# Window attention on eight cores: scores of two heads in 64-row tiles, softmax divided after the value product, biases on a row of ones

## Chip, cores and metric

One Trainium2 chip, all eight cores, the same program on each with its own image of the batch. The metric is the device time in microseconds of the slowest core.

## The reference, cut to what matters

Four layers act on `x` of shape (8, 16, 16, 192), float32: an attention block (L0), a bottleneck (L1), a Fourier mixer (L2), and a second attention block (L3). The change touches the two attention blocks, which have this form (12 heads of 16 channels, windows of 14 x 14 in an image padded to 28 x 28, so four windows with 196, 28, 28 and 4 real positions):

```python
xn = layernorm(x) * ln1_g + ln1_b                       # then padded with zeros, cut in windows
q, k, v = split_heads(xn @ qkv_w + qkv_b)               # 196 positions a window
attn = (q * 16 ** -0.5) @ k.T                           # 196 x 196 a head
attn = attn + rel_h[:, :, :, None] + rel_w[:, :, None]  # einsum of q with rel_pos_h, rel_pos_w
attn = softmax(attn)
out = (attn @ v) @ proj_w + proj_b
x = x + out                                             # windows put back, padding cut off
x = x + gelu(layernorm(x) @ mlp_w1 + mlp_b1) @ mlp_w2 + mlp_b2
```

## The kernel before

Each core holds one image: 256 tokens by 192 channels, in two tiles of 128 tokens. All engines run programs of their own, written out in order by hand; semaphores join them. An attention block has three parts.

The front (`front_pe`, `front_dve`, `front_act`): normed tokens are turned to channels by tokens (`xnT`, two halves of 96 channels), and query, key and value products follow. `q_img` holds for each head 124 rows: 96 channels of its half, of which a mask keeps the head's 16 with the scale, and 28 rows with the head's relative terms by row and column. `k_win` holds the keys of the same half with a one-hot pattern in its last 28 rows, so one product gives scores with relative terms. The relative terms are made token by token (L450) and turned by `turned` (L483): the first heads in the front, the last heads between the first scores. Biases are added when a product is copied out of PSUM (L821, L826, L717, L721, L738).

The attention loop goes over 16 units (`UNIT_ORDER`): twelve full ones (one head, two tiles of 112 queries against 196 keys), three of border queries (four heads in column tiles of 32), one for the corner. At step s TensorE makes the scores of unit s (L516, L527, L520) and turns the probabilities of unit s - 3 (L542). VectorE takes maxima (L772), inverts sums (L765) and normalises (L778). ScalarE takes exponentials with their sums (L853), and copies turned probabilities out (L359), a few by VectorE. Output products follow in groups of four heads, a quad (`outputs_full` L562, `outputs_border` L576, `outputs_corner` L588), with `v_win`, whose columns 16 to 31 of a head are ones. `save_outputs` copies a quad's outputs (L748), `projection` (L595) multiplies them, and VectorE adds the result to the residual (L795).

The MLP part follows (L655, L648). `keep_warm` (L167) issues products of no use where TensorE would stand. SyncE issues the weights' transfers in the order of use (L172); it waits for a zeroing (L379) ahead of the relative positions. GpSimd fills padded keys and values (L373), gathers windows (L397), masks the queries of four heads (L387), and copies border queries (L407, L411).

## Time and profile before

| | |
|---|---|
| median of 3 runs | 137.21 us (137.15 to 137.35) |
| profiled execution | 137.28 us |
| its span, slowest core | 135.5 us (all cores 134.1 to 135.5) |
| TensorE busy | 128.3 us, 95% |
| VectorE, ScalarE, GpSimd busy | 73.1, 78.3, 23.4 us |
| DMA moved | 6.66 MB |

The span reaches from the first to the last instruction of a core; the time has some 1.8 us around it. A busy time is a sum over instructions; a matmul's own duration reaches to the modelled end of its pass through the array, so that several overlap, and the chain of waits shows better how fast they follow one another. Fp32 matmuls appear as two instructions each.

### The profile page before, as it was taken

The numbers are of one execution on the slowest core, as the hardware profiler recorded it, in microseconds if no ns is written. First come the engines' busy times: TensorE is split into PE (matmuls) and PEld (weight loads), VectorE is DVE, ScalarE is ACT, GpSimd is POOL, SyncE is SP. The second block draws the span as 40 slices with busy tenths as digits, with TensorE's granted clock in tenths as the row PEclk, the third lists the DMA queues.
The fourth block names the chain that finished last, engine by engine and source line by source line (L and its number), as shares of the span: only waits on it lengthen the run. The fifth ranks groups of instructions, "written<-read, shape, count | busy, mean of one in ns | idle before, by whom it ended". The sixth has DMA issues, their size and how long they took to land.

```text
span 135.5 us, 3426 instructions; the slowest of 8 cores (134.1 to 135.5 us)
## 1 busy us (share of the span) xinstructions
PE 128.3 (95%) x1344; PEld 105.8 (78%) x1344; DVE 73.1 (54%) x239; ACT 78.3 (58%) x235; POOL 23.4 (17%) x52
## 2 busy tenths in 40 slices
PE   6999999999999979998999999999989999998992
PEld 6987977576868869996778897888766767787991
DVE  6511867997877570044301471558898797473002
ACT  4557088599669337261526018639689696816420
POOL 8026400100000059307200003600010000003000
PEclk9999999999999999999999999999999999999999
DMA  4659940000007860398100000000000000000001
GB/s 93 144 91 105 219 126 9 5 0 0 5 0 139 209 189 15 63 192 230 37 0 5 0 0 0 5 0 5 0 7 0 0 5 0 5 0 0 5 0 58
DMA packets 5544, 6.66 MB, mean 49 GB/s; under 512 B 552, under 2 KB 4264, under 8 KB 5528
## 3 DMA queue, kind: packets, MB, share of 16 engines
q1 hardware_dynamic: 5384, 6.34, 21.9%
q8 instruction: 11, 0.18, 0.5%
q10 hardware_dynamic: 144, 0.10, 0.3%
q14 instruction: 5, 0.04, 0.1%
HBM read 6.24 MB, written 0.20 MB: 47 GB/s over the span
## 4 chain that ended last, share of the span: by engine, by line
PE 82%; DVE 14%; issue 1%; POOL 1%; POOLq 0%
PE ps L167 12%; PE ps L542 10%; PE ps L516 10%; PE ps L655 8%; PE ps L434 6%; PE ps L483 6%; PE ps L648 5%; PE ps L562 4%; PE ps L595 3%; DVE neg_max L772 2%; PE ps L527 2%; DVE probs L778 2%; DVE q_img L731 2%; DVE x_n L224 2%; PE ps L450 2%; PE ps L460 2%
## 5 line engine op out<-in xcount | busy, mean ns | idle before, releaser
L853 ACT ACTIVATE probs<-ps,neg_max 112x196 f32<-112x196 f32 (+1 forms) x62 | 26.2, 438 | 9.1 <-DVE neg_max L772 8.8
L167 PE MATMUL ps<-idle_operand 128*128 128x128 f32 x166 | 24.2, 301 | 1.1 <-DVE idle_operand L1157 1.1
L167 PEld LDWEIGHTS ps<-idle_operand 128*128 128x128 f32 x166 | 22.7, 215 | 1.7 <-DVE idle_operand L1157 1.1
L772 DVE TENSOR_REDUCE neg_max<-ps 112x2 f32<-112x392 f32 (+2 forms) x32 | 17.4, 549 | 5.1 <-PE ps L516 2.9
L516 PE MATMUL ps<-L_k_win,q_img 124*112 124x196 f32 x96 | 19.8, 335 | 0.4 <-issue 0.4
L542 PE MATMUL ps<-constants_and_vectors,probs 112*98 112x112 f32 (+1 forms) x124 | 18.1, 270 | 1.1 <-DVE probs L778 1.1
L542 PEld LDWEIGHTS ps<-constants_and_vectors,probs 112*98 112x98 f32 (+1 forms) x124 | 11.8, 127 | 7.3 <-DVE probs L778 4.7
L778 DVE TENSOR_SCALAR probs<-probs,inv 112x196 f32<-112x196 f32 (+1 forms) x62 | 17.0, 316 | 0.1
L516 PEld LDWEIGHTS ps<-L_k_win,q_img 124*112 124x112 f32 x96 | 14.8, 176 | 2.4 <-issue 2.4
L853 ACT ACTIVATION_READ_ACCUMULATOR probs<-ps,neg_max 112x1 f32 (+1 forms) x62 | 13.3, 215 | 0.0
L359 ACT COPY probsT<-ps 98x448 f32<-98x448 f32 (+1 forms) x24 | 13.2, 556 | 0.2
L177 ACT ACT_TABLE_LOAD x9 | 11.5, 1283 | 1.3 <-PEq L1226 1.2
L655 PE MATMUL ps<-xnT,L_w 96*128 96x256 f32 x48 | 11.8, 382 | 0.0
L806 DVE TENSOR_TENSOR x_res<-x_res,ps 128x192 f32<-128x192 f32 x4 | 1.4, 349 | 17.9 <-PE ps L648 17.9
L863 ACT ACTIVATE hT<-ps,constants_and_vectors 128x256 f32<-128x256 f32 x12 | 5.7, 472 | 7.4 <-PE ps L655 7.4
L420 POOL TENSOR_TENSOR x_res<-x_res,vectors_along_channels 128x192 f32<-128x192 f32 x4 | 2.4, 590 | 43.9 <-DVE x_n L224 43.9
L655 PEld LDWEIGHTS ps<-xnT,L_w 96*128 96x128 f32 x48 | 8.8, 190 | 1.2 <-ACT xnT L236 0.3
L205 ACT ACTIVATE L_ln_std<-L_ln_moments,epsilon 128x1 f32<-128x1 f32 x8 | 2.4, 295 | 11.8 <-DVE L_ln_moments L200 11.8
L648 PE MATMUL ps<-L_w,hT 128*128 128x192 f32 x48 | 9.1, 326 | 0.0
L648 PEld LDWEIGHTS ps<-L_w,hT 128*128 128x128 f32 x48 | 8.3, 190 | 0.4
L838 ACT COPY q_img<-ps 28x512 f32<-28x512 f32 x8 | 4.6, 576 | 6.8 <-PE ps L483 6.6
L236 ACT ACTIVATE xnT<-ps,constants_and_vectors 96x256 f32<-96x256 f32 x5 | 2.8, 561 | 9.1 <-PE ps L230 9.1
(108 smaller groups left out, 185.9 us busy)
## 6 DMA issues: line engine op xcount, KB each, us to landing
L_w<-in_L_conv_mlp_w SPq DMA_DIRECT2D x4, 576.0 KB, 8.6
L_w_qkv<-in_L_conv_qkv_w SPq DMA_DIRECT2D x2, 432.0 KB, 6.6
L_w_proj<-in_L_proj SPq DMA_DIRECT2D x2, 288.0 KB, 6.5
vectors_along_channels<-in_along SPq DMA_DIRECT2D x1, 384.0 KB, 5.0
L_k_win<-in_key_onehot SPq DMA_DIRECT2D x4, 85.8 KB
L_rel_pos<-in_L_rel_pos SPq DMA_DIRECT2D x12, 24.5 KB, 2.2
dft<-in_dft SPq DMA_DIRECT2D x1, 288.0 KB, 5.8
idft<-in_idft SPq DMA_DIRECT2D x1, 288.0 KB, 6.6
```

Of the source, the lines that this page charges most:

```text
L167: nc.tensor.matmul(ps[:, bank, 0:128], idle[:, :], idle[:, :], start=True, stop=True)
L177: nc.scalar.activation(unused[:, n:n + 1], epsilon[:, 0:1], function)
L359: copy(dst, PT[u][:, 0:cols]).then_inc(pt_saved[by_vector(u)], 1)
L434: mm = nc.tensor.matmul(ps[0:CH, bank, 0:TOK], w_qkv[:, k, at:at + CH], xnT[:, k, :], start=k == 0, stop=k == 1)
L483: mm = nc.tensor.matmul(dst, rel_tok[m][:, b, heads, :].rearrange("p e k -> p (e k)"), ident, start=m == 0 and b == 0, stop=m == 1 and b = ...
L516: mm = nc.tensor.matmul(S[bank][0:QHALF, t, :], q_img[:, n, QHALF * t:QHALF * t + QHALF], k_win[:, n // HH, 0, :], start=True, stop=True, ...
L542: mm = nc.tensor.transpose(PT[u][:, at:at + q], probs[0:q, u % RING, t, HALF * k:HALF * k + HALF], start[0:q, 0:q])
L648: return nc.tensor.matmul(ps[:, Y_BANKS[t], 0:C], hT[:, f, 128 * t:128 * t + 128], w2[:, f, :], start=f == 0, stop=f == FT - 1)
L655: mm = nc.tensor.matmul(ps[:, H_BANKS[f % 3], 0:TOK], w1[:, k, 128 * f:128 * f + 128], xnT[:, k, :], start=k == 0, stop=k == 1)
L772: nc.vector.tensor_reduce(neg_max[0:q, s % RING, 0:n], S[s % 3][0:q, 0:n, :], AXX, ALU.max, negate=True).then_inc(max_done, 1)
L778: nm = nc.vector.tensor_scalar(probs[0:q, p % RING, t, :], probs[0:q, p % RING, t, :], inv[0:q, p % RING, t:t + 1], None, ALU.mult)
L853: ex = nc.scalar.activation(probs[0:q, s % RING, t, :], S[s % 3][0:q, t, :], ACT.Exp, bias=neg_max[0:q, s % RING, t:t + 1], accum_out=sums ...
```

## The change

Queries and keys get 64 rows a head pair instead of 124 a head: 32 channels (two heads, one masked away) and 32 rows of relative terms with the one-hot pattern. Two heads lie at rows 0 to 63 and 64 to 127 of `q_pair` and `k_pair`, and their scores are issued in turn, in 64-row tiles with a PSUM bank each. The loop goes over eight pairs of units (`PAIRS`); the border queries and corners are two of the pairs. The maxima stay; the exponentials no longer give sums, and nothing normalises the probabilities. The ones columns of `v_win` make the sums in rows 16 to 31 of each head's outputs, and VectorE copies them over all 32 rows (a shuffle), inverts them and multiplies the outputs (`save_outputs_dve`), after the last maxima. Biases come in as a row of ones in `xnT` and `x_win` against a bias row in the weights. VectorE adds masked queries and relative terms in one instruction per head pair (`queries_dve`) and places keys; GpSimd copies border keys. Relative terms are turned in 32 products instead of 16: 8 in the front, then behind the first scores 8 for the other parity of heads (`turned_outer`) and 16 of half width for the inner heads (`turned_inner`). `k_pair` and `v_win` are shared by both blocks, and the one-hot pattern is loaded once in six pieces. A PE wait for ones, and bank numbers, change with it.

```diff
-                        for t in range(n):
-                            nm = nc.vector.tensor_scalar(probs[0:q, p % RING, t, :], probs[0:q, p % RING, t, :],
-                                                         inv[0:q, p % RING, t:t + 1], None, ALU.mult)
...
-                                                      accum_out=sums[0:q, s % RING, t:t + 1])
...
+PAIRS = [("full", 0, 0), ("full", 1, 0), ("full", 0, 2), ("full", 1, 2), ("borders", None, None), ("full", 0, 1),
+         ("last_borders", None, None), ("full", 1, 1)]
+UNIT_ORDER = [pair for pair in PAIRS for _ in range(2)]
...
+Q_ORDER = [(0, 0), (1, 0), (0, 1), (0, 2), (1, 2), (1, 1)]
...
+SUMS_OVER_ALL = [HD + n % HD for n in range(2 * HD)]
+SAVED_BY_VECTOR = (1, 3, 5, 7, 9, 11)
 RING = 8
...
+        kv_loads = [(k_pair[32 * q:32 * q + 32, slot, :, :], a["key_onehot"])
+                    for q, slot in ((1, 0), (3, 0), (0, 2), (2, 2), (1, 1), (3, 1))]
...
+            qkv_loads = [(w_qkv[:, 0, :], a[f"{L}_qkv"][0:CH + 1]), (w_qkv[0:CH, 1, :], a[f"{L}_qkv"][CH + 1:])]
+            rel_loads = [(rel_pos[HD * e:HD * e + HD, :, REL_COLUMN[e], :], a[f"{L}_rel_pos"]) for e in range(8)]
...
+            def s_bank(u):
+                return (u + 2) % 4
...
+            S = [ps[:, b, 0:2 * KEYS].rearrange("p (t k) -> p t k", t=2) for b in range(4)]
+            PT = [ps[0:HALF, (4, 6)[u % 2], :] for u in range(UNITS)]
+            O_BANKS = (5, 7, 5)
...
+            def border_keys_pool(pool):
...
+                for q, slots in ((0, slice(0, 2)), (2, slice(0, 2)), (1, slice(2, 3)), (3, slice(2, 3))):
+                    for w in (1, 2, 3):
+                        ry, rz = real[w]
+                        rows = slice(32 * q, 32 * q + 32)
+                        dst = k_pair[rows, slots, w, 0:REAL[w]].rearrange("c s (y z) -> c s y z", z=rz.stop - rz.start)
+                        nc.gpsimd.tensor_copy(dst, k_img[rows, 0:slots.stop - slots.start, ry, rz]
+                                              ).then_inc(k_border, 1)
...
+                for banks, at, done in ((Q_BANKS, 0, q_product), (K_BANKS, 256, k_product)):
+                    for part in range(2):
+                        for k in range(2):
+                            mm = nc.tensor.matmul(ps[:, banks[part], 0:TOK],
+                                                  w_qkv[0:CH + 1 - k, k, at + 128 * part:at + 128 * part + 128],
+                                                  xnT[0:CH + 1 - k, k, :], start=k == 0, stop=k == 1)
+                        mm.then_inc(done, 1)
...
+                turned_outer(pe, 0)
...
+            def turned_inner(pe):
+                first_part = [ident.rearrange("p (j g z) -> p j g z", g=2, z=SIDE)[:, :, 0, :],
+                              ident.rearrange("p (j y g) -> p j y g", g=2, y=SIDE)[:, :, :, 0]]
+                for par in range(2):
+                    for m in range(2):
+                        for b in range(PARTS):
+                            dst = ps[:, TURN_BANKS[2], TOK * par:TOK * par + TOK].rearrange("r (y z) -> r y z", z=SIDE)
+                            dst = dst[:, 4 * b:4 * b + 4, :] if m == 0 else \
+                                dst[:, :, 4 * b:4 * b + 4].rearrange("r y j -> r j y")
+                            mm = nc.tensor.matmul(dst, rel_tok[m][:, b, par, 0:4, :].rearrange("p e k -> p (e k)"),
+                                                  first_part[m], start=m == 0 and b == 0,
+                                                  stop=m == 1 and b == PARTS - 1, skip_group_check=True)
+                mm.then_inc(rel_turned[2], 1)
+            def scores(pe, pair):
+                kind, par, slot = PAIRS[pair]
+                if pair == 0:
+                    pe.wait_ge(k_placed, 4)
                     pe.wait_ge(kv_loaded, 16 * len(kv_loads))
+                if pair == 1:
+                    pe.wait_ge(v_saved, 4)
+                if kind == "full":
+                    pe.wait_ge(q_ready, Q_ORDER.index((par, slot)) + 1)
+                else:
+                    pe.wait_ge(k_border, 12)
+                    pe.wait_ge(cols_ready, 3)
+                if pair >= 2:
+                    pe.wait_ge(exp_done, 2 * pair - 2)
+                for t in range(2):
+                    for at in range(2):
+                        bank, rows = s_bank(2 * pair + at), rows_in(at)
+                        if kind == "full":
+                            mm = nc.tensor.matmul(S[bank][0:QHALF, t, :],
+                                                  q_pair[rows, par, slot, QHALF * t:QHALF * t + QHALF],
+                                                  k_pair[rows, slot, 0, :], start=True, stop=True, skip_group_check=True)
+                            continue
+                        if kind == "last_borders" and t == 1:
+                            for n in range(3):
...
+            def transposes(pe, u):
+                pe.wait_ge(exp_done, u + 1)
...
+                scores(pe, 0)
+                turned_outer(pe, 1)
+                turned_inner(pe)
+                for pair in range(1, len(PAIRS)):
+                    scores(pe, pair)
+                    transposes(pe, 2 * pair - 2)
+                    transposes(pe, 2 * pair - 1)
+                    if pair == 3:
...
+                    if pair == 6:
+                        for quad in range(2):
                             outputs_border(pe, quad).then_inc(pv_done, 1)
...
+                outputs_corner(pe).then_inc(corner_done, 1)
+                pe.wait_ge(proj_loaded, 16 * len(proj_loads))
+                for quad in range(2):
+                    pe.wait_ge(o_saved, quad + 1)
+                    projection(pe, 0, [quad])
+                outputs_border(pe, 2)
+                outputs_full(pe, 2).then_inc(pv_done, 1)
                 pe.wait_ge(corner_saved, 1)
...
+            def place_keys_dve(dve, q, slots):
...
+                nc.vector.tensor_copy(dst, src).then_inc(k_placed, 1)
+            def queries_dve(dve, n):
...
+                at = TOK * par if inner else TOK * slot
+                dve.wait_ge(rel_turned[2 if inner else par], 1)
+                nc.vector.scalar_tensor_tensor(q_pair[:, par, slot, :].rearrange("c (y z) -> c y z", z=SIDE),
+                                               qT[:, :, slot % 2, :], q_mask(2 * inner + par),
+                                               ps[:, bank, at:at + TOK].rearrange("c (y z) -> c y z", z=SIDE),
+                                               ALU.mult, ALU.add).then_inc(q_ready, 1)
...
+            def save_outputs_dve(dve, quad):
+                dve.wait_ge(pv_done, quad + 1)
+                nc.vector.stream_shuffle(inv[:, quad, :], ps[:, O_BANKS[quad], 0:TOK], SUMS_OVER_ALL).then_inc(sums_spread, 1)
+                dve.wait_ge(sums_spread, quad + 1)
+                nc.vector.reciprocal(inv[:, quad, :], inv[:, quad, :]).then_inc(sums_inverted, 1)
+                dve.wait_ge(sums_inverted, quad + 1)
+                nc.vector.tensor_tensor(oT[:, quad, :], ps[:, O_BANKS[quad], 0:TOK], inv[:, quad, :], ALU.mult
+                                        ).then_inc(o_saved, 1)
+            def invert_corner_dve(dve):
                 dve.wait_ge(corner_done, 1)
+                nc.vector.stream_shuffle(corner_inv[:, :], corner, SUMS_OVER_ALL).then_inc(corner_spread, 1)
+                dve.wait_ge(corner_spread, 1)
...
+                for pair in range(len(PAIRS)):
+                    maxima_dve(dve, 2 * pair)
+                    maxima_dve(dve, 2 * pair + 1)
+                    if 2 * pair + 1 < len(Q_ORDER):
+                        queries_dve(dve, 2 * pair + 1)
+                    if 2 * pair + 2 < len(Q_ORDER):
+                        queries_dve(dve, 2 * pair + 2)
...
+                    if pair == 7:
+                        save_outputs_dve(dve, 0)
+                        save_outputs_dve(dve, 1)
...
+                invert_corner_dve(dve)
+                save_corner_dve(dve, slice(0, QUADS - 1))
+                save_outputs_dve(dve, QUADS - 1)
+                save_corner_dve(dve, slice(QUADS - 1, QUADS))
...
+            def exponentials_act(act, u):
...
+                for t in range(2):
+                    ex = nc.scalar.activation(probs[0:rows, u % RING, t, :], S[s_bank(u)][0:rows, t, :], ACT.Exp,
+                                              bias=neg_max[0:rows, u % RING, t:t + 1])
+                ex.then_inc(exp_done, 1)
...
+                for pair in range(len(PAIRS)):
+                    for u in (2 * pair - 2, 2 * pair - 1):
+                        exponentials_act(act, u + 2)
+                        if u >= 0 and not by_vector(u):
+                            save_pt(nc.scalar.copy, act, u)
...
+                sp.wait_ge(A0["rel_pos_zeroed"], 2)
...
+                waits.append((kv_loaded, issue(sp, kv_loads, kv_loaded)))
```

## Rows read from the trace of the kernel before

**Rows 1.** The page: granted clock by slice, and the chain's shares by engine.

```profile
PEclk9999999999999999999999999999999999999999
...
PE 82%; DVE 14%; issue 1%; POOL 1%; POOLq 0%
```

**Rows 2.** One stretch, engines' busy time, clock, DMA share, GB/s.

```profile
91.06:119.42 28.36, 27.61 (x386) 21.15 (x387) 22.24 (x76) 22.45 (x81) 0.90 (x3) 1.00 0.01 3
```

**Rows 3.** The chain in order of time: start, us, what.

```profile
11.71 1.30 PE ps L450 x64
...
15.35 1.79 PE ps L483 x16
...
17.91 2.20 PE ps L516 x12
20.11 1.02 PE ps L483 x8
...
29.01 0.67 PE ps L516 x4
...
30.28 0.80 PE ps L527 x16
31.08 0.52 PE ps L542 x4
31.60 0.80 PE ps L562 x16
...
33.26 0.39 PE ps L576 x32
...
40.19 0.33 PE ps L595 x2
...
42.44 0.90 PE ps L542 x8
...
50.56 2.83 PE ps L655 x12
```

**Rows 4.** Weight loads by shape: line, names, shapes, count, busy us, mean ns.

```profile
L483 PEld LDWEIGHTS ps<-constants_and_vectors,rel_by_token_rows 128*128 128x128 f32 x16 | 2.0, 192 | 0.0
...
L483 PEld LDWEIGHTS ps<-constants_and_vectors,rel_by_token_rows 128*64 128x64 f32 x16 | 1.7, 136 | 0.5 <-issue 0.5
```

**Rows 5.** ScalarE in order of time: start, us, instruction.

```profile
34.99 0.42 ACT L853 ACTIVATE probs<-ps,neg_max 128x196 f32<-128x196 f32 x1 [1.27 <-DVE neg_max L772]
35.31 0.19 ACT L853 ACTIVATION_READ_ACCUMULATOR probs<-ps,neg_max 128x1 f32 x1
35.40 0.41 ACT L853 ACTIVATE probs<-ps,neg_max 128x196 f32<-128x196 f32 x1
...
35.80 0.53 ACT L359 COPY probsT<-ps 98x448 f32<-98x448 f32 x1
```

**Rows 6.** VectorE in order of time, two maxima merged.

```profile
19.08 1.04 DVE L772 TENSOR_REDUCE neg_max<-ps 112x2 f32<-112x392 f32 x2
```

**Rows 7.** VectorE by shape.

```profile
L765 DVE RECIPROCAL inv<-sums 112x2 f32<-112x2 f32 x24 | 3.9, 161 | 1.2 <-ACT probs L853 1.0
...
L748 DVE COPY oT<-ps 128x256 f32<-128x256 f32 x4 | 1.7, 422 | 2.1 <-PE ps L562 2.1
...
L765 DVE RECIPROCAL inv<-sums 128x1 f32<-128x1 f32 x2 | 0.3, 154 | 0.0
```

**Rows 8.** The chain at the attention's end.

```profile
46.27 0.37 DVE x_res L795
```

**Rows 9.** SyncE's issue in order of time, then issues until 10 us with KB and landing.

```profile
1.66 0.43 SPq L172 DMA_DIRECT2D L_w_qkv<-in_L_conv_qkv_w  x1
...
L_w_qkv<-in_L_conv_qkv_w SPq DMA_DIRECT2D x1, 432.0 KB, 5.0
...
vectors_along_channels<-in_along SPq DMA_DIRECT2D x1, 96.0 KB, 6.5
```

**Rows 10.** TensorE's longest waits: total us, times, longest.

```profile
PE ps L230 <- DVE x_n L224: 1.9, 5, 0.5
```

More of the change, by code:

```diff
@@ L540, in transposes @@
                     for k in range(2):
-                        at = {"full": 2 * QHALF * k + QHALF * t, "edge": 256 * t + 128 * k, "corner": 128 * k}[kind]
+                        at = 2 * QHALF * k + QHALF * t if is_full else 256 * t + 128 * k
                         mm = nc.tensor.transpose(PT[u][:, at:at + q], probs[0:q, u % RING, t, HALF * k:HALF * k + HALF],
@@ L632, in attention_pe @@
+                transposes(pe, UNITS - 2)
+                transposes(pe, UNITS - 1)
+                outputs_corner(pe).then_inc(corner_done, 1)
[5 more added lines that the diff above has]
+                outputs_full(pe, 2).then_inc(pv_done, 1)
                 pe.wait_ge(corner_saved, 1)
-                projection(pe, 1, range(last))
+                projection(pe, 1, range(2))
@@ L696, in front_dve, with q_mask @@
+            def q_mask(n):
+                return constants("q_masks")[:, n:n + 1]
             def front_dve(dve):
@@ L703, in front_dve @@
                     N1.normalise_dve(dve, t)
+                if first:
+                    for tile in (xnT, x_win):
+                        nc.vector.memset(tile[CH:CH + 1, 0, :], 1.0).then_inc(ones_set, 1)
+                    nc.vector.memset(rel_tok[1][:, :, :, :, :], 0.0).then_inc(rel_zeroed[1], 1)
                 dve.wait_ge(start_loaded, 16)
                 N1.save_dve(dve)
+                dve.wait_ge(k_saved, 2)
+                for q, slots in ((0, slice(0, 2)), (2, slice(0, 2)), (1, slice(2, 3)), (3, slice(2, 3))):
+                    place_keys_dve(dve, q, slots)
@@ L744, in attention_block, with maxima_dve @@
-            OUTPUTS_AT = [max(FULL_END[quad], BORDER[quad]) + 7 for quad in range(QUADS)]
-            def save_outputs(copy, eng, quad):
-                eng.wait_ge(pv_done, quad + 1)
-                copy(oT[:, quad, :], ps[:, 5, 0:TOK]).then_inc(o_saved, 1)
-            def save_corner(dve, quads):
-                dve.wait_ge(corner_done, 1)
+                queries_dve(dve, 0)
+            def maxima_dve(dve, u):
+                rows = QHALF if UNIT_ORDER[u][0] == "full" else 128
+                dve.wait_ge(s_ready, u + 1)
+                nc.vector.tensor_reduce(neg_max[0:rows, u % RING, :], S[s_bank(u)][0:rows, :, :], AXX, ALU.max,
+                                        negate=True).then_inc(max_done, 1)
@@ L827, in front_act @@
-                ev.then_inc(k_saved[0], 1)
+                for part in range(2):
+                    act.wait_ge(q_product, part + 1)
+                    nc.scalar.copy(qT[:, :, part, :], ps[:, Q_BANKS[part], 0:TOK].rearrange("c (y z) -> c y z", z=SIDE)
+                                   ).then_inc(q_saved, 1)
+                for part in range(2):
+                    act.wait_ge(k_product, part + 1)
+                    nc.scalar.copy(kT[:, part, :], ps[:, K_BANKS[part], 0:TOK]).then_inc(k_saved, 1)
@@ new lines, in front_act @@
+                nc.scalar.copy(v_win[:, 0:2, :, 0:HD],
+                               ps[0:HALF, V_BANKS[0], 0:2 * C].rearrange("k (t h d) -> k t h d", t=2, d=HD)
+                               ).then_inc(v_saved, 1)
+                act.wait_ge(v_product, 2)
+                act.wait_ge(values_filled, 4)
+                for w in range(1, WINDOWS):
+                    rows = slice(32 * (w - 1), 32 * (w - 1) + REAL[w])
+                    nc.scalar.copy(v_win[0:REAL[w], w + 1, :, 0:HD],
+                                   ps[rows, V_BANKS[1], 0:C].rearrange("k (h d) -> k h d", d=HD)).then_inc(v_saved, 1)
@@ new lines, in exponentials_act @@
+            def exponentials_act(act, u):
+                rows = QHALF if UNIT_ORDER[u][0] == "full" else 128
+                act.wait_ge(max_done, u + 1)
+                if u >= RING:
+                    act.wait_ge(t_done, u + 1 - RING)
+                for t in range(2):
+                    ex = nc.scalar.activation(probs[0:rows, u % RING, t, :], S[s_bank(u)][0:rows, t, :], ACT.Exp,
+                                              bias=neg_max[0:rows, u % RING, t:t + 1])
+                ex.then_inc(exp_done, 1)
@@ L1194, in layout @@
         proj = np.zeros((4, 32, QUADS, C), np.float32)
-        proj[:, 0:HD] = a[f"{L}_conv_proj_w"].reshape(QUADS, 4, HD, C).transpose(1, 2, 0, 3)
+        of_head = a[f"{L}_conv_proj_w"].reshape(HEADS, HD, C)
+        for quad, heads in enumerate(QUAD_HEADS):
+            for j, head in enumerate(heads):
+                proj[j, 0:HD, quad] = of_head[head]
         proj[0, HD, 0] = a[f"{L}_conv_proj_b"]
```

559 lines of the change are left out of this document (202 added, 357 removed).

## Prediction

> **What bounds the kernel now.** First the page: the chain of waits lies on TensorE for 82% of the span, and its granted clock is full (2.4 GHz) in every slice [rows 1]. Then the stretches: block 3's attention, from 91.06 to 119.42 us, has TensorE busy 27.6 of 28.4 us, VectorE 22.2 and ScalarE 22.5 [rows 2]; block 0's runs from 17.91 to 46.27, the same length [rows 3, 8]. So I work out one block and count it twice, and ask what TensorE has to do and where it will newly wait. Last the pieces of the chain: they give TensorE's real pace, where the duration of one matmul is a latency [rows 3]. The profiled execution took 137.28 us with a span of 135.5; the median of the runs is 137.21, so a change of the span is added to 137.2. A change under 0.2% (0.27 us) can't be told from none here.
>
> **TensorE's list.** A head's scores cost 0.67 us (4 instructions of 196 columns), twelve heads 8.0. In 64-row tiles two heads stream side by side. No row shows row tiles. Column tiles are shown: 16 instructions of the same 196 columns take 0.80 us where untiled they would take 2.7 [rows 3], so they overlap 3.4 fold out of 4. A pair of heads thus lies between 0.67 (full overlap) and 1.34 (none). I take 0.67, the column tiles being the nearest row. A change of tile shape costs: four transposes take 0.45 within the run of eight and 0.52 behind tiled work; the tiled 0.80 stands against 0.67 for as many columns a tile [rows 3]. So 0.12 a change, two changes a pair. A pair's scores are 0.8, its eight transposes 0.9 + 0.12 = 1.0. The two border pairs, in eight tiles, are 0.8 each too, for three border units of 0.8 [rows 3] and a corner unit with a third of their matmuls or less, which I put at 0.3.
> The Trainium skill, TensorEngine Tiling (Array Packing), Key Properties, says that tiles work in parallel and that a change of mode drains the array. By its Theoretical Speedup a pair is 0.67; fully serial it would be 1.34. The 0.12 us of the rows is what a change costs here.
>
> Relative terms stream 112 columns for 84: 1.30 becomes 1.73, +0.43. Turning them was 8 matmuls in the front (1.79) and two groups of 1.02. Now it is 8 in the front, 8 for the other parity (1.79), and 16 for the inner heads: 32 instructions that stream 64 columns but load 128 columns of weights. By columns streamed that is 32 x 0.056 = 1.8 us; by weights it is 32 x 0.112 = 3.6 (the pace of the 16 with 128 of both [rows 3]). The loads' own rows, 192 ns for 128 columns and 136 for 64 [rows 4], give 0.875 ns a column, 0.112 for 128, so I take 3.6; 1.8 is the lower end.
>
> What differs in the stage: before, 8.0 + 2.7 (borders and corner) + 2.05 (turning) + 7.4 (15.5 units of transposes at 0.48) = 20.2 us; after, 8 pairs x 0.8 + 8 x 1.0 + 5.4 = 19.8. Output, corner and projection products stay. TensorE's list hardly shrinks: what the tiles save the turning takes.
>
> **The other engines.** ScalarE loses the accumulator reads: an exponential hands over after 0.32 us (34.99 to 35.31) instead of 0.41 (to 35.40), so 0.65 a unit; a copy of turned probabilities is 0.53 [rows 5]. Its pace is 1.85 us a pair (two units, one copy). VectorE loses reciprocals and normalising. It keeps maxima (0.50 from start to start [rows 6]), and gains six copies of about 0.55 and six query sums; one such sum passes over 256 columns, between a copy of them, 0.42 [rows 7], and the 0.50 of a maximum over 392. I take 0.45. VectorE's four placings of keys (at most 0.5 each) lie under the relative products and the values; cost nothing, bare they would be 1.5.
>
> New is the division of outputs, per quad a shuffle (as a copy, 0.42), a reciprocal of 256 columns and a product (0.42), each waiting for the last. The reciprocal is the disputed price: no row has it wide. One column takes 154 ns, two take 161 [rows 7], 7 ns for one more, where a copy of 256 columns pays at most 1.6 each. Ends: 0.42 us (as a copy) and 0.154 + 255 x 0.007 = 1.94. I take 1.94, since the two rows are reciprocals. A division is then s = 2.9 us with 0.1 of handing over, against a plain copy of 0.42 before; at the low end s = 1.35.
> The Trainium skill, VectorE: DVE Perf Modes, First, the fixed hardware budget, says that the reciprocal is an iterative divide with a repeat count of 8. With the clock of 0.96 GHz in its Specifications, 256 x 8 cycles is an estimate of 2.13 us, and the sum would come out 1.2 us longer. By that rule this change costs time whatever TensorE gains. The step from 154 to 161 agrees in direction; it is too small a base to prove it.
>
> **Laid end to end, block 0.** Before, value products covered ScalarE's copies between turning and scores. Now turning is last in the front and ends at 17.91 + 0.43 = 18.3; the first query sum and its signal stand bare, and scores start at 18.9, +1.0. Pair 0 ends 19.7, turning 25.1, all of VectorE's and ScalarE's work hidden under it. Pair 1's scores to 25.9, transposes of pair 0 to 26.9. VectorE needs two maxima and the fourth query sum behind 25.9, till 27.4: TensorE waits 0.5. Pair 2 to 28.2, transposes to 29.2, pair 3 to 30.0. From here ScalarE is late by 0.2 or 0.3 at most transposes: transposes to 31.3, outputs (0.8) to 32.1, pair 4 to 32.9, transposes 33.9, pair 5 34.7, transposes 35.85, outputs 36.65, pair 6 37.45, transposes 38.45, borders' outputs (twice 0.39 [rows 3]) 39.3, pair 7 40.1. Before, the last scores ended at 40.19 [rows 3]. The loop has won back the 1.0 and holds some 2.4 us of waits with those of the tail.
>
> The tail: VectorE ends the last maximum at 41.1 and then divides quad 0 (till 44.0) and quad 1 (46.9); both outputs were ready at 39.3, but the program puts the divisions behind the maxima. TensorE is through transposes and corners at 43.75 and stands. Projection of quad 1 (0.33), last borders and outputs (0.5 and 0.8) end 48.6. Last division till 51.5, projection 0.33, first residual sum at 51.9, where it is 46.27 now [rows 8]: +5.6 a block, 11.2 in all, 148.4. Behind it nothing changes.
>
> Transfers: the query weights land 5.0 us after an issue at 1.66 [rows 9], at 6.7, and are needed at 8.9; a quarter more bytes and one issue more fit. The zeroing that SyncE waits for is shorter (1568 columns for 2352). Two more relative loads and four more of key constants stand ahead of the value biases, which took 6.5 us to land [rows 9]; I put them 3 to 5 us later, so that GpSimd's fills and then ScalarE's border copies, with the first exponentials queued behind, end by 20.4 to 22.5. Turning hides that till 25.1. Cost nothing; without the cover up to 2 us, in block 0 alone. GpSimd's key and query copies end before pair 4.
>
> **Rivals.**
> A. As laid, 148.4; chance 0.50. Its own range is 144.5 to 151: turning at 1.8 gives -3.6; reciprocals at 5 ns a column give -3.0, at 8 ns +1.5.
> B. The reciprocal streams like a copy. Quad 1 is divided at 43.8, as TensorE is free; the last outputs end at 45.8, the residual sum starts at 47.55: +1.3 a block, 139.8. For it: no wide row. Against: the 7 ns. Chance 0.14.
> C. The other side: with the same cheap reciprocal TensorE stays the bound, as now, and the loop's 2.4 us of waits vanish, since ScalarE's 1.85 a pair is no longer than TensorE's 1.8 plus outputs. -1.1 a block, 135.0. It decides from the point at which over 1.3 of the 2.4 are gone. Chance 0.20.
> D. The 64-row tiles do not overlap: six pairs at 0.67 more, part of it in waits, some 3 us a block on top of A: 154. Chance 0.05.
> E. In each tail TensorE stands twice for nearly 3 us with 2 us of work between. In the rows it stands 0.5 at most behind its start [rows 10], with the clock never down. At 1.2 GHz the first twelve MLP instructions alone cost 2.83 more [rows 3]: 2 to 2.8 a block on top of A, 153. Chance 0.11.
>
> Faster by over 0.2%: C, 0.19 with its nearest edge left out. Within 0.2%: 0.04, between B and C. Slower: 0.77. The range leaves out the faster half of C, and D with the upper part of E: 136 to 153.
>
> **What would show it.** Reciprocals of 128 x 256 at about 1.9 us (A) or 0.4 (B, C); eight score instructions in 0.67 to 0.8 us (or 1.34, D); the 32 turning instructions in 3.6; TensorE idle ahead of its projections with VectorE as the releaser; the first residual sum at 51.9; the granted clock behind the tail. I am wrong if the reciprocal is cheap, or if the wait before the projection is short for another reason.

## The result

The changed kernel takes 167.34 us (median of 4 runs, 166.86 to 168.01) against 137.24 beside it (137.15 to 137.35): a ratio of 1.220, 95% interval 1.214 to 1.225. The prediction was 148.4, range 136.0 to 153.0: the side was right, but the change cost 30.1 us where I gave 11.2.

The page of the changed kernel (its slowest core, span 165.1 us, execution 166.86), against [rows 1]: TensorE's granted clock by slice of 4.1 us, the DMA engines' busy tenths, and the chain's shares.

```profile
PEclk9995559999999975599999999999999999656999
DMA  3238891000000496102590000000000000000001
...
PE 66%; DVE 16%; DMA 10%; ACT 2%; issue 2%; SPq 1%; POOL 0%; POOLq 0%
```

Before, the chain held no DMA and the clock never fell. Now 10% of the span hangs on a transfer, and the clock falls to half (1.2 GHz) in three places: the front of block 0 and both tails. The chain shows which transfer it is, and SyncE's row shows what issuing it took.

```profile
2.12 16.94 DMA L_w_qkv<-in_L_qkv
19.06 0.14 issue
19.20 1.19 PE ps L429 x2
```

```profile
1.65 4.62 SPq L188 DMA_DIRECT2D L_w_qkv<-in_L_qkv  x2
6.31 5.16 SPq L188 DMA_DIRECT2D L_rel_pos<-in_L_rel_pos  x8
```

The weights of queries, keys and values land at 19.1 us; before, at 6.7 [rows 9]. Their two issues took 4.6 us, where an issue elsewhere takes 0.4. Between 2 and 7 us the DMA engines lie nearly idle for long. The first row is their busy tenths in slices of 0.125 us; the second is the idle stretch, and its last number but one is the mean busy share of the 16 engines, 0.06, which is one engine in sixteen.

```profile
DMA  2479999630090000000000000000000000010038
...
3.40:6.40 3.00, 3.00 (x22) 3.00 (x22) 2.77 (x8) 0.59 (x2) 2.79 (x4) 1.00 0.06 5
```

Next the stretches. Each row has the duration, the busy times of TensorE, its weight loads, VectorE, ScalarE and GpSimd, then the granted clock, the DMA share and GB/s. The stretches are block 0's front (from the weights' landing until the outer terms are turned), its attention up to the last scores' start, its tail up to the MLP's idle products, then the same three of block 3.

```profile
19.20:31.88 12.68, 12.64 (x116) 10.08 (x116) 1.89 (x6) 3.45 (x9) 3.62 (x16) 0.76 0.47 94
31.88:53.37 21.49, 19.78 (x294) 15.49 (x294) 13.09 (x26) 11.24 (x32) 0.60 (x3) 1.00 0.01 2
53.37:67.95 14.58, 10.24 (x134) 7.30 (x134) 10.20 (x23) 5.68 (x13) 0.00 (x0) 0.71 0.61 119
...
103.29:112.94 9.65, 9.61 (x116) 7.93 (x116) 1.89 (x5) 4.69 (x11) 3.40 (x16) 1.00 0.01 2
112.94:134.44 21.50, 19.79 (x294) 15.48 (x294) 13.10 (x26) 11.25 (x32) 0.60 (x3) 1.00 0.01 2
134.44:149.02 14.58, 10.24 (x133) 7.30 (x134) 10.21 (x23) 5.68 (x13) 0.00 (x0) 0.74 0.01 2
```

The loop is the same in both blocks, 21.5 us. Block 0's front took 12.68 where block 3's took 9.65 at full clock: 3.0 us of half clock. The tail, in the chain (against [rows 3, 8]), where L722, L724 and L726 are the shuffle, the reciprocal and the product of a division:

```profile
53.37 0.87 PE ps L515 x8
...
54.27 0.98 DVE neg_max L716 x2
55.25 0.44 DVE inverse_sums L722
...
55.71 1.76 DVE inverse_sums L724
...
57.49 0.36 DVE oT L726
57.86 0.44 DVE inverse_sums L722
...
58.32 1.76 DVE inverse_sums L724
...
60.11 0.43 DVE oT L726
...
60.59 1.01 PE ps L598 x2
61.59 0.59 PE ps L578 x32
62.18 1.35 PE ps L563 x16
```

The three groups at the end took 0.33, 0.39 and 0.80 before; 1.01, 0.59 and 1.35 are their price at half clock. Ahead of them TensorE had waited 1.00, 0.56 and 1.55 us, and the clock fell during the last of these waits: it is 0.79 over 58.00 to 60.55 us and 0.50 from 60.55 on.

### The profile page after: what moved, and what is told of

It reads as the page before. It is cut to its first block, busy times and chain, and to the rows that moved or that the text cites. A ratio compares the mean times of both kernels' runs of the same rounds, so it can differ in the third digit from the quotient of the medians.

```text
span 165.1 us, 3437 instructions; the slowest of 8 cores (162.7 to 165.1 us)
## 1 busy us (share of the span) xinstructions
PE 137.2 (83%) x1420; PEld 113.2 (69%) x1420; DVE 73.5 (45%) x170; ACT 65.6 (40%) x157; POOL 30.0 (18%) x74
## 3 DMA queue, kind: packets, MB, share of 16 engines
q1 hardware_dynamic: 5700, 6.89, 19.1%
## 4 chain that ended last, share of the span: by engine, by line
PE 66%; DVE 16%; DMA 10%; ACT 2%; issue 2%; SPq 1%; POOL 0%; POOLq 0%
DMA L_w_qkv<-in_L_qkv 10%; PE ps L183 9%; PE ps L649 7%; DVE inverse_sums L724 6%; PE ps L429 6%; PE ps L475 5%; PE ps L515 4%; PE ps L642 4%; PE ps L490 4%; PE ps L547 4%; DVE neg_max L716 4%; PE ps L563 4%; PE ps L598 3%; PE ps L442 2%; PE ps L451 2%
## 5 line engine op out<-in xcount | busy, mean ns | idle before, releaser
L821 ACT ACTIVATE probs<-ps,neg_max 112x196 f32<-112x196 f32 (+1 forms) x64 | 23.6, 432 | 23.7 <-DVE neg_max L716 23.5
L716 DVE TENSOR_REDUCE neg_max<-ps 112x2 f32<-112x392 f32 (+1 forms) x32 | 16.6, 561 | 15.4 <-PE ps L515 10.9
L429 PE MATMUL ps<-xnT,L_w_qkv 97*128 97x256 f32 (+1 forms) x32 | 10.4, 497 | 11.5 <-DMA L_w_qkv<-in_L_qkv 11.4
L429 PEld LDWEIGHTS ps<-xnT,L_w_qkv 97*128 97x128 f32 (+1 forms) x32 | 8.1, 258 | 13.4 <-issue 11.6
L598 PE MATMUL ps<-L_w_proj,oT 128*128 128x192 f32 x24 | 9.8, 542 | 5.6 <-DVE oT L726 5.6
L515 PE MATMUL ps<-k_pair,q_pair 64*112 64x196 f32 x96 | 11.1, 348 | 2.6 <-DVE q_pair L682 2.6
L193 ACT ACT_TABLE_LOAD x9 | 11.5, 1283 | 1.3 <-PEq L1213 1.2
L598 PEld LDWEIGHTS ps<-L_w_proj,oT 128*128 128x128 f32 x24 | 6.2, 299 | 8.4 <-DVE oT L726 7.2
L649 PE MATMUL ps<-xnT,L_w 96*128 96x256 f32 x48 | 11.8, 382 | 0.0
L724 DVE RECIPROCAL inverse_sums<-inverse_sums 128x256 f32<-128x256 f32 x6 | 10.5, 1753 | 0.2
L515 PEld LDWEIGHTS ps<-k_pair,q_pair 64*112 64x112 f32 x96 | 7.3, 172 | 4.2 <-issue 2.3
L682 DVE SCALAR_TENSOR_TENSOR q_pair<-qT,constants_and_vectors,ps 128x256 f32<-128x256 f32 x12 | 5.4, 476 | 8.9 <-PE ps L475 8.9
```

Of the source, the lines that this page charges most:

```text
L193: nc.scalar.activation(unused[:, n:n + 1], epsilon[:, 0:1], function)
L429: mm = nc.tensor.matmul(ps[:, banks[part], 0:TOK], w_qkv[0:CH + 1 - k, k, at + 128 * part:at + 128 * part + 128], xnT[0:CH + 1 - k, k, :], ...
L515: mm = nc.tensor.matmul(S[bank][0:QHALF, t, :], q_pair[rows, par, slot, QHALF * t:QHALF * t + QHALF], k_pair[rows, slot, 0, :], start=True ...
L598: mm = nc.tensor.matmul(ps[:, P_BANKS[t], 0:C], oT[:, quad, 128 * t:128 * t + 128], w_proj[:, quad, :], start=quad == 0, stop=quad == QUAD ...
L649: mm = nc.tensor.matmul(ps[:, H_BANKS[f % 3], 0:TOK], w1[:, k, 128 * f:128 * f + 128], xnT[0:CH, k, :], start=k == 0, stop=k == 1)
L716: nc.vector.tensor_reduce(neg_max[0:rows, u % RING, :], S[s_bank(u)][0:rows, :, :], AXX, ALU.max, negate=True).then_inc(max_done, 1)
```

## The experiments

All are compared with the kernel before on the same chip, at 137.1 to 137.3 us. Times are medians; "span" is of single cores. The code shown is cut to the lines that matter.

**The weights.** The same bytes, in as many issues, in another shape:

```diff
-qkv_loads = [(w_qkv[:, 0, :], qkv[0:CH + 1]), (w_qkv[0:CH, 1, :], qkv[CH + 1:])]
+qkv_loads = [(w_qkv[0:CH, :, :], qkv[0:C].rearrange("(k p) n -> p k n", p=CH)),
+             (w_qkv[CH:CH + 1, 0, :], qkv[C:])]
```

The bias row moves to the end of the array in memory to allow it.

> The changed kernel with the same bytes of query, key and value weights in the same number of issues, laid out otherwise: one transfer of 96 rows by 2 x 704 columns and one of the single bias row, instead of one of 97 rows and one of 96. Theory (the 97-row transfer goes one row after the other through one DMA engine): the weights are there when TensorE is ready, as before the change, which takes away the 10.3 us that the first scores of block 0 came too late, and the front of block 0 runs at 2.4 GHz again, another 3.0 us: 167.3 - 13.3 = 154.0 us, range 152.5 to 156. Rival (a quarter more bytes and the queue behind them made the weights late): the bytes and the issues are the same, so the time stays within 1 us of 167.3.

Measured: 155.88 us, 11.5 less, within the expected range. The two issues took 0.82 us. And the reverse, 97 rows in the kernel before:

```diff
-w_qkv = sb(L + "_w_qkv", [CH, 2, 3 * C])
+w_qkv = sb(L + "_w_qkv", [CH + 1, 2, 3 * C])
-qkv_loads = [(w_qkv[:, :, :], qkv_w.rearrange("(k p) n -> p k n", p=CH))]
+qkv_loads = [(w_qkv[:, 0, :], qkv[0:CH + 1]), (w_qkv[0:CH, 1, :], qkv[CH + 1:])]
```

> The kernel before, whose query, key and value weights come as one transfer of 97 rows (the bias row between, which nothing reads) and one of 96, 576 columns each; nothing else is changed. Theory (one DMA engine for 97 rows): rows of 2.3 KB at about 0.12 us each land at about 14 us instead of 6.7, TensorE's first product starts some 6 us later, and its clock falls to 1.2 GHz meanwhile, which costs up to 3 us more in the front: 137.2 + 6 to 9 = 143 to 147 us. Rival (the lateness came with the change's extra bytes, its zeroed relative tables or its eight DMA issues): no more than 1 us over 137.2.

Measured: 151.1 us, 13.9 more than before and above the 143 to 147 expected. Its chain, then the same products before:

```profile
2.11 13.69 DMA L_w_qkv<-in_L_qkv
15.80 0.14 issue
15.94 5.40 PE ps L434 x12
```

```profile
8.91 2.80 PE ps L434 x12
```

The products start 7.0 us later and take 2.6 longer at half clock, which lasted from 15.94 to 27 us at least on this core. On another core the mean clock of that stretch was 0.82, and its span is 144.5 us; two cores of eight are like that, the others have 148.1 to 149.1. My expectation had a fall of the clock in it, but sized it at 3 us at most.

97 rows of 2304 bytes took 13.69 us and 97 of 2816 bytes 16.94: in both about 16.2 GB/s, so the time goes by bytes, at a low rate. The kernel before moved 432 KB in 5.0 us [rows 9], 88 GB/s. The two runs settle it: the shape, not the bytes or the queue, made the weights late. Why this shape is slow, the busy share of 0.06 shows: one engine of sixteen worked on it. The Trainium skill, DMA: Bandwidth & Descriptors, section Why a DMA increments its semaphore by 16 and not by 1, says that a transfer is spread over the largest number of engines up to 16 that divides its rows: 96 rows go over 16, and 97, a prime, over one. The trace agrees, with its share of 0.06 while only this transfer was under way.

**The front.** In the 96-row version the first product starts at 9.33 us, and on its slowest core the sixteen products take 5.38 us, where they take 3.70 at full clock. VectorE's memset is ahead:

```profile
7.40 1.55 DVE rel_by_token_cols L702
8.95 0.29 DVE xnT L257
9.33 5.38 PE ps L430 x16
```

```diff
-nc.vector.memset(rel_tok[1][:, :, :, :, :], 0.0).then_inc(rel_zeroed[1], 1)
 dve.wait_ge(start_loaded, 16)
 N1.save_dve(dve)
+if first:
+    nc.vector.memset(rel_tok[1][:, :, :, :, :], 0.0).then_inc(rel_zeroed[1], 1)
```

> The 96-row version, in which VectorE zeroes the table of relative terms after it has saved the second half of the normalised input instead of ahead of it. In the 96-row version that memset took 1.55 us ahead of the save in block 0, TensorE waited 1.82 us, its clock fell and the sixteen query and key products took 5.38 us against 3.70 in block 3. Theory: the products start 0.4 us sooner (8.9 us, as before the change) and run at 2.4 GHz: 2.1 us less than the 96-row version, 153.8 us. Rival (the clock falls there anyway, for what lies before): 0.4 us less at most, 155.5 us.

Measured: 153.56 us, 2.3 less, as expected. Its slowest core:

```profile
2.12 6.26 DMA L_w_qkv<-in_L_qkv
8.38 0.14 issue
8.51 3.70 PE ps L430 x16
```

Moving this memset from GpSimd to VectorE had thus cost 0.8 us of delay and 1.7 us of clock. The clock part struck only some cores: two of eight in the 96-row version's profiled execution, the two with the longest spans (153.9 and 154.0 us). Why the others kept their clock in the same wait stays open. The rows also show that the 96-row transfer lands at 8.4 us on this core, not at the 6.7 of the prediction, and that the products now start on it.

**The tail's clock.** Idle products of TensorE in the 96-row version's waits:

```diff
+keep_warm(3, 2)
 transposes(pe, UNITS - 2)
 ...
 for quad in range(2):
+    keep_warm(2 + 4 * quad, 0)
     pe.wait_ge(o_saved, quad + 1)
 ...
 projection(pe, 1, range(2))
+keep_warm(9, 0)
```

> The 96-row version with idle matrix products in the waits of each block's tail: 3 before the last transposes, 2 and 6 before the first two waits for a divided output, 9 before the last. Theory (the tail's excess over what was laid out is its instructions at 1.2 GHz): the granted clock stays at 2.4 GHz through the tail, and each block's attention is 2 to 2.5 us shorter, so 4 to 5 us less than the 96-row version: about 149.5 us. Rival 1 (VectorE's divisions alone set the tail): the clock is back but the time falls by under 1 us a block, since what TensorE does there lies beside the divisions. Rival 2 (the throttle does not follow idleness here): the clock falls all the same, the time is within 0.5 us of the 96-row version or above it.

Measured: the clock is back (1.000 on six cores of eight), and those cores' spans are 148.1 or 148.2 us. In the 96-row version the six cores whose front ran at full clock had 151.6 to 152.8, so the tails' clock was worth 3.4 to 4.7 us. But the median is 153.3, only 2.6 less (151.62 to 155.33), since one to three cores in each execution took 1.6 to 5.3 us more. In the profiled execution these are two cores with 149.8 us, and their delay is the front's lost clock: the sixteen products took 5.38 us there and 3.70 on the six others. No trace shows what the two longer executions met. The theory holds for the undisturbed core.

**The tail's order.** TensorE made the last quad's outputs behind its wait for two divisions. They need not wait:

```diff
-O_BANKS = (5, 7, 5)
+O_BANKS = (5, 7, 0)
 outputs_corner(pe).then_inc(corner_done, 1)
+outputs_border(pe, 2)
+outputs_full(pe, 2).then_inc(pv_done, 1)
 for quad in range(2):
+    keep_warm(4 * quad, 1)
     pe.wait_ge(o_saved, quad + 1)
     projection(pe, 0, [quad])
-outputs_border(pe, 2)
-outputs_full(pe, 2).then_inc(pv_done, 1)
 ...
+keep_warm(9, 1)
```

The idle products are 3, 4 and 9 here, where they were 3, 2, 6 and 9.

> The 96-row version with two edits of the tail: the last four heads' outputs go to a bank of their own, free by then, so TensorE makes them ahead of its wait for the first divided output; and idle matrix products stand in the waits (3, 4 and 9). Against the version with idle products alone (148.2 us span on its undisturbed cores, 153.3 us median), where TensorE made these outputs only after the second division. Theory (the tail is a row of VectorE's divisions once the clock is held): the third division follows the corner's at once, about 1 us a block less, a span of 146.2 us on undisturbed cores, a time of 149 to 151 us by how far TensorE's instruction fetch is held up on the slowest core. Rival (TensorE's own order set the tail): 2 to 3 us a block less.

Measured: 149.57 us, undisturbed spans 146.1: the first theory, to 0.1 us. With the clock held, the tail is VectorE's row of divisions. (The 9 idle products end 0.2 us behind the last one.)

**Divisions.** Their reciprocals as copies, so that outputs are multiplied by the sums, first in the 96-row version:

```diff
-nc.vector.reciprocal(inv[:, quad, :], inv[:, quad, :])
+nc.vector.tensor_copy(inv[:, quad, :], inv[:, quad, :])
```

> The 96-row version with each reciprocal over 128 x 256 sums replaced by a copy of the same shape, so that the outputs are multiplied by the sums instead of divided. Theory (all three divisions of a block are on the path that ends last): a copy of 256 columns takes about 0.4 us instead of 1.75, three times a block on the path: 4.0 us a block, 8 us less than the 96-row version, about 146 us. Rival (TensorE's transposes and products set the tail and only the last division is waited for): 1.35 us a block, 2.7 us less, about 151.3 us.

Measured: 151.36 us, 4.5 less (ratio to before 1.100 to 1.108). The median meets the rival's 151.3, but the slowest core does not tell the price. In the profiled execution seven cores of eight have 1.3 to 4.7 us behind 50 us in which TensorE waited for nothing that the profile shows. The eighth has a span of 143.3 us (151.6 to 154.0 without the edit), with its clock full, so the theory's 8 us fit it better than the rival. The core with the longest span, 150.5:

```profile
51.48 0.56 PE ps L183 x5
52.03 3.93 issue
55.96 2.71 PE ps L183 x11
```

**Everything together.** The edits above except the copies, the first query sum hidden behind a turning, and a division brought forward, with the border outputs that it needs:

```diff
-scores(pe, 0)
 turned_outer(pe, 1)
+scores(pe, 0)
 turned_inner(pe)
 ...
+if pair == 6:
+    outputs_border(pe, 0).then_inc(pv_done, 1)
 transposes(pe, 2 * pair - 2)
 ...
 if pair == 6:
-    for quad in range(2):
-        outputs_border(pe, quad).then_inc(pv_done, 1)
+    outputs_border(pe, 1).then_inc(pv_done, 1)
 ...
-if pair == 7:
-    save_outputs_dve(dve, 0)
-    save_outputs_dve(dve, 1)
+if pair >= 6:
+    save_outputs_dve(dve, pair - 6)
```

> Everything together: 96 rows, the memset after the save, idle products and outputs first in the tail, the first query sum hidden behind the second turning of relative terms (TensorE turns both outer parts ahead of the first scores), and the first division in the loop's seventh pair instead of its eighth. Theory: from the span of the outputs-first version (about 146.2 us), 2.1 us for the front, 0.6 us a block for the query sum, 0.9 us a block for the division that fills a gap of VectorE: 141.1 us span on undisturbed cores, 143 to 145 us as a time, still slower than the kernel before, since the wider turning, the broader front and two divisions in the tail remain. Rival (the change's loop is faster than the kernel before and only accidents hid it): 137 us or less.

Measured: 156.41 us, 11 to 13 more than expected: a clear miss. VectorE and TensorE at the place:

```profile
38.91 1.75 DVE L730 RECIPROCAL inverse_sums<-inverse_sums 128x256 f32<-128x256 f32 x1
40.70 0.42 DVE L732 TENSOR_TENSOR oT<-ps,inverse_sums 128x256 f32<-128x256 f32 x1
41.04 1.03 DVE L722 TENSOR_REDUCE neg_max<-ps 112x2 f32<-112x392 f32 x2
```

```profile
40.00:44.00 4.00, 1.33 (x11) 0.94 (x10) 3.93 (x7) 2.37 (x7) 0.00 (x0) 1.00 0.86 171
44.00:46.00 2.00, 1.90 (x93) 1.65 (x97) 1.22 (x7) 1.68 (x3) 0.00 (x0) 0.86 0.98 245
46.00:49.00 3.00, 3.00 (x21) 2.39 (x14) 2.16 (x4) 0.74 (x2) 0.00 (x0) 0.52 0.98 207
```

The early division stands ahead of the last maxima, which start at 41.04 us though their scores were there at 39.1. Their exponentials, and TensorE behind them, wait for it, and the clock falls after TensorE was busy 1.33 of 4 us. The core also stood still for 1.92 us later on. The same with the division and its border outputs back in their places:

> The version with everything except the division in the seventh pair, which is back in the eighth: 96 rows, memset after the save, idle products and outputs first in the tail, first query sum behind the second turning. In the version with everything the early division stood ahead of VectorE's last maxima, TensorE was busy 1.33 us of the 4 us from 40 to 44 us and fell to 1.2 GHz after it. Theory: the outputs-first version's 146.1 us span less 2.1 us for the front and 0.6 us a block for the query sum, 142.8 us on undisturbed cores, as a time 145 to 146.5 us. Rival (the query sum or the front, not the division, lengthened the version with everything): 150 us or more.

Measured: 146.11 us, 1.064 of before (1.061 to 1.066), undisturbed spans 142.9 to 144.3, as expected. In two of five executions one core had 148.7 or 150.4 us (150.47 and 152.22 as times); the profiled execution is such a one:

```profile
45.73 0.17 PE ps L599
45.90 5.21 issue
51.11 1.97 PE ps L599 x5
```

The second wave of weight loads is in flight then, from the last scores on. The instruction queue (q8 in the profile) is what ties the standstill to a fetch. On the seven undisturbed cores it moved a packet between 39.8 and 41.1 us; on this one the packet came at 48.7, and TensorE went on 2.4 us behind it. The loads were moved behind the outputs:

```diff
-sp.wait_ge(A0["s_ready"], UNITS)
+sp.wait_ge(A0["pv_done"], QUADS)
```

> The best version with the second wave of weight loads issued when block 0's last outputs are made, some 5 us later than at its last scores. Theory (the instruction fetch of TensorE waits behind these transfers, which had one core in eight at 148.7 or 150.4 us in two of five runs): no core of any run above 145 us of span, median 145.5 to 146.1 us, and the loads still arrive in time. Rival (fetch stalls are independent of these loads): runs of 150 us and more as often as before.

Measured: 146.12 us, all 32 spans of four executions between 142.9 and 144.3, and the packet of q8 comes between 39.9 and 41.0 us on all eight cores. No core stood still. Four executions alone would prove little after two bad ones of five; the count over all versions stands further down. That TensorE's instructions came late behind the loads fits these rows; that this packet is TensorE's own is inferred from its place in time.

**What is left.** Divisions again, in the best version; the first try left the idle products in:

> The same as the version before it in this series (everything except the early division), with each reciprocal over 128 x 256 sums replaced by a copy, so that outputs are multiplied by the sums. Theory (VectorE's row of divisions is what is left in the tail, until TensorE's own work shows at about 1 us less than the full 4.2 us): 3 to 4 us a block less, a span of 135 to 137 us, a time of 137.5 to 139.5 us, that is, the new loop with a free reciprocal only draws level with the kernel before. Rival (the new loop is faster in itself, as the cheap-reciprocal rival of the prediction had it, 135.0 us): 135 us or less.

Measured: 145.25 us, only 0.9 less: a miss of the design, since the idle products (0.89 and 2.01 us a block) now set the end themselves. One execution of four had a core at 152.3 us. Without the last two groups of them:

```diff
-    keep_warm(4 * quad, 1)
 ...
-keep_warm(9, 1)
```

> The best version with copies in place of the reciprocals over 128 x 256 sums (outputs are multiplied by the sums), and without the 4 and the 9 idle products of the tail, which in the run before it kept TensorE busy 0.89 and 2.01 us a block after the outputs. Theory (the divisions' 4.2 us a block lie on the path): TensorE's last projection ends 2.6 to 2.9 us a block sooner than with the idle products, 5.5 us less than 145.3: 139.8 us, range 139 to 141, which is also what the prediction's cheap-reciprocal rival gave. Rival (the clock falls again without idle products and eats the gain): 143 us or more.

Measured: 139.76 us, clock 1.000 on all cores; one execution of four, at 145.61, had a core that stood out. TensorE goes from the last outputs straight through its projections:

```profile
44.65 0.70 PE ps L564 x16
45.35 1.96 PE ps L599 x10
...
47.33 0.36 DVE x_res L774
```

The two edits together are worth 6.4 us (146.1 - 139.8). With the reciprocals in place the 9 idle products had ended 0.2 us behind the last division in each block, so about 5.9 us are the reciprocals'. Then the inner turning, of which the column half is left out, without the late loads first:

```diff
-for m in range(2):
+for m in range(1):
```

> The best version with only the row half of the inner relative terms turned (16 of 32 records a block; the column half is left out of the queries of the third slot). Theory (the inner turning is TensorE work on the path for its whole length of 3.7 us, and is most of what is left over the kernel before): 1.86 us a block less, 3.7 us in all, 142.4 us. Rival (the loop behind it is held by the maxima and exponentials, which get the same start either way, so the turning is cover): less than 1.5 us in all.

Measured: 147.3 us, with spans from 140.8 to 148.1: in the profiled execution all eight cores stood still, 0.4 to 3.5 us from 47 us on. It tells nothing of the turning. With the late loads:

> The late-loads version (146.12 us) with only the row half of the inner relative terms turned. Theory (the inner turning lies on the path for its whole length): 1.8 us a block less, 3.6 us in all, 142.5 us, every core's span between 139.5 and 141.5. Rival (it is cover for the maxima and exponentials behind it): at most 1.5 us less, 144.6 us or more.

Measured: 142.5 us, spans 139.9 to 141.0 in the profiled execution. The inner turning with late loads first, halved second:

```profile
21.24 3.71 PE ps L491 x32
```

```profile
21.23 1.93 PE ps L491 x16
```

3.6 us for half, as much as the rows of both blocks say (twice 1.78), so this half is all path. For the whole it makes about 7.2 us, an estimate.

The last two runs also say most about the standstills. With the loads early, cores stood out in two of five, one of four, one of four and four of four executions (the four best versions in the order shown); with the loads late, in none of eight. On nine standing cores of five versions TensorE went on 2.4 to 2.9 us behind a late q8 packet. One case is against the loads as the only cause: a core of the halved turning stood still again at 115.13 and 122.19 us, for 0.7 and 1.5 us, with a DMA share of 0.04 at most. There too it went on 2.5 to 2.7 us behind such a packet.

**The tiles.** In the 96-row version, first the order of the two tiles, then both heads in one tile:

```diff
-for t in range(2):
-    for at in range(2):
+for at in range(2):
+    for t in range(2):
```

> The 96-row version with the two loops of the scores interchanged, so that both products of one head's 64-row tile are issued before the other's: no neighbouring instructions use different row tiles except at one seam. Theory (two row tiles work at once, which makes a pair of heads 0.88 us instead of 4 x 0.335 = 1.34): 0.46 us more in each of six pairs and 0.5 in each of two with borders, 3.8 us a block at most, and as TensorE also waits 2.0 us a block in the tail for ScalarE, between 5 and 7.6 us more than the 96-row version: 161 to 163.5 us. Rival (the order does not matter, tiles overlap or do not whatever stands between): within 1 us of 155.9.

```diff
-bank, rows = s_bank(2 * pair + at), rows_in(at)
+bank, rows = s_bank(2 * pair + at), rows_in(0)
```

> The 96-row version in which both heads of a pair read their queries and keys from rows 0 to 63, so that all scores go through one row tile of TensorE; the scores of the second head of each pair are thus those of the first. Interchanging the order of the two tiles had changed nothing (a pair took 0.93 us against 0.92). Theory A (the two row tiles overlap, and the order within eight instructions is absorbed): a pair of heads takes 4 products one after the other, 1.34 to 1.47 us as two heads did before the change, so up to 0.5 us more in each of eight pairs, 5 to 8 us more than 155.9. Theory B (a product of 64 rows takes half the time of one of 124 whatever stands beside it): nothing changes, within 1 us of 155.9.

Measured: 155.43 us for the order, no change; 164.75 us for one tile, 8.9 more, just above the 5 to 8 expected. The scores' rows by form (busy us, mean ns), in the 96-row version and with one tile:

```profile
L516 PE MATMUL ps<-k_pair,q_pair 64*112 64x196 f32 x96 | 11.1, 348 | 2.6 <-DVE q_pair L683 2.6
```

```profile
L516 PE MATMUL ps<-k_pair,q_pair 64*112 64x196 f32 x96 | 18.9, 337 | 2.6 <-DVE q_pair L683 2.6
```

Two row tiles do overlap: a pair takes 0.92 us against 1.57 in one (busy time over 12 pairs). That their order is free within eight instructions is measured; why is open.

## Why the prediction missed

The terms, against the changed kernel's trace unless another is named. Two of its rows:

```profile
L724 DVE RECIPROCAL inverse_sums<-inverse_sums 128x256 f32<-128x256 f32 x6 | 10.5, 1753 | 0.2
```

```profile
35.41 3.52 PE ps L490 x32
```

- **Turning 3.6, the low end 1.8.** 3.52. Right, and on the path in full as far as it was taken out. Relative products 1.73: 1.68.
- **A pair of scores 0.8.** 0.88 to 0.92, mis-sized by 0.1. Rival D fell.
- **Query sum 0.45.** 0.476, and the first stood bare (0.63 until the scores).
- **The reciprocal 1.94, a division 2.9.** 1.753 and 2.6. Right side, 10% too dear; the estimate of 2.13 beside it was further off. Rivals B and C fell. B's 139.8 is what the best version with free reciprocals took, but that version's order of the tail and hidden query sum were not in B's sum, so luck has a part in it.
- **The loop**, 15.0 us from the turning's end to the last scores' end: 15.3.
- **The tail**, 11.8 from there to the first residual sum: 13.1, and 11.5 with idle products added (54.47 on the profiled core, the scores ended at 43.01). The order of waits was right; the clock was rival E, with chance 0.11. I took it as unlikely since the longest wait of the rows was 0.5 us, but such rows can't exclude what a 1.0 and a 1.55 us wait do. E's size, 4 to 5.6 us for both blocks, was near the 3.4 to 4.7 measured.
- **Failed: the weights' transfer, put at nothing.** This step said that the query weights land at 6.7 us and that "a quarter more bytes and one issue more fit". They landed at 19.1. I had scaled the bytes and counted the issues, and not looked at the shape, 97 rows for 96. It cost 11.5 us, the largest part of the miss, and no rival held it.
- **Left out: the memset.** The zeroing that moved to VectorE ahead of the save had no term. 2.3 us.

Against the forecast of 148.4 the time was 18.9 us too long: 11.5 by the row too many, 2.3 by the memset, 3.4 to 4.7 by the tails' clock, and 0.4 to 1.7 by small terms. Without the first three the changed kernel would stand near 149 to 150 us, an estimate, so the sum of TensorE's and VectorE's work held within 2 us, in part since its errors have opposite signs (a pair of scores too cheap, a reciprocal too dear). What failed is what lay around it.

Against the kernel before, in steps between medians: 11.5 (one row too many), 2.3 (memset), 6.3 (the tail's clock and order, 155.88 to 149.57), 1.1 (query sum, and what the edits share: 149.57 - 2.32 - 146.11), and 8.9 left (146.1 against 137.2). The last contains about 5.9 for the reciprocals and 7.2 for the inner turning. These exceed it by 4.2, so everything else in the change together, tiles, unnormalised probabilities and the turning that fell away, is estimated to gain about 4 us; no run separates it. No version tried beat the kernel before.

## What to carry on

Before a transfer's cost is set to nothing, its number of rows is a term like its bytes: one row for a bias made this one over three times as long. A wait of TensorE can be paid again in the work behind it: here waits of 1.0, 0.56 and 1.55 us in a tail went with 3.4 to 4.7 us of lost clock in two blocks, so waits of this size need a price for the clock when they are laid out. When filler work is put into waits, take it out again before the next experiment, or it becomes what is measured.

## What the runs showed of the hardware

- A 97-row transfer moves 16.2 GB/s, with one DMA engine of sixteen busy (share 0.06). The two issues took 4.62 us with it, and 0.82 with 96 rows; in the kernel before with 97 rows they took 1.82, so the row count alone does not set this.
- A reciprocal of 256 columns takes 1.753 us, 6.8 ns a column, and a shuffle of 256 columns out of PSUM 0.44.
- TensorE stood still for 0.4 to 6.6 us without a releaser in the profile, mostly while the second wave of weight loads was in flight, and went on 2.4 to 2.9 us behind a late packet of the instruction queue. In all eight executions with the loads 5 us later no core stood out.
